# Local attention in eight sandwiched blocks: 96 queries on the partitions, or two blocks of 64 with the row sums from the exponent

## The chip, the cores and the metric

One Trainium2 chip, all 8 of its cores. Core c computes batch element c (512 tokens of 128 features) with its own copy of all weights; the cores exchange nothing. The metric is the device time of one execution in microseconds, that of the slowest core.

## The reference

Eight sub-blocks run one after the other, each inside a normalisation and a residual. The change touches the two blocks of local attention: the first has 6 layers of 16 heads with a window of 32, the second 2 layers of 8 heads with a window of 64. A layer, cut to what matters (H heads, 64 values a head, window w):

```python
h = shift_tokens(x)                              # upper half of the features comes from the token before
q, k, v = split(h @ Wqkv)
q, k = l2norm(q) * qs, l2norm(k) * ks
q, k = rotary(q, scale), rotary(k, 1 / scale)
# query i sees keys i-w .. i
sim = einsum('...ie,...je->...ij', q, k) * 8.0
attn = softmax(where(mask, -max, sim))
x = x + einsum('...ij,...je->...ie', attn, v) @ Wo
h = layernorm(shift_tokens(x))
a, g = split(h @ W1 + b1)
x = x + (a * gelu(g)) @ W2 + b2
```

All is float32; only the mask is bfloat16.

## The kernel before, in words

`local_layers` builds both local-attention blocks, here called the first stage (`l0ffn`, 6 layers, window 32) and the second stage (`l1ffn`, 2 layers, window 64). A layer is done in two chunks of 256 tokens (`TC`), so there are 12 chunks in the first stage and 4 in the second. Each engine has a list of work written out by hand; engines meet at semaphores (`PE.at(i, "S", n)` is the count that stands for the scores n of chunk i).

Chunk i has these parts. Its input is turned (`turn_input`, L1113), kept on ScalarE as a rounded upper part (`keep_input`, L813) and on VectorE as the rest (`rest_of_input`, L961). Four units u, queries and keys of two tiles of 128 tokens, are projected (`project`, L1119, three passes of 512 columns per half), squared on ScalarE (L821), summed (`norms`, L971), rooted on ScalarE (`root`, L827, with its table load), rotated on VectorE (`rotate`, L984 and L990) and scaled on GpSimd (L780, L787), and turned (`turn_unit`, L1155, kept by L835). Values are projected in pieces of 512 columns, all into PSUM bank 7 (`project_values`, L1119), and each is copied by VectorE before the next may start (`keep_values`, L1015).

Attention goes in NU units of eight heads. Before, the 256 tokens are cut into blocks of QT = 128 - window queries (96, 96, 64 in the first stage: 3 blocks of 2 groups of heads, NU = 6; four blocks of 64 in the second, NU = 4). The keys of such a block are at most 128. A unit n is: the mask written into two banks by an identity matmul (L1170) and eight heads added (L1174, `scores`); the negated maximum (VectorE, `maximum`, L1004); eight exponents (ScalarE, `exponent`, L844); row sum and reciprocal (VectorE, `sums`, L1008, L1010); the multiply by the reciprocal (GpSimd, L796); eight transposes (`turn_probs`, L1184) kept by ScalarE (`keep_probs`, L851); eight matmuls with the values (`weigh_values`, L1201), kept by ScalarE (`keep_out`, L857). Rows and columns outside a block are zero, which GpSimd's fills at the stage's start provide (va and pr, L774 and L775); the other engines wait for all fills (`pads`).

The attention of chunk i is laid over the end of chunk i-1: its mixing of heads (`mix_heads`, L1210), `add_attention` (L1020), and the MLP (L1219 to L1247), which depend on one another step by step. From the scores of unit 2 on only attention is left, and the next chunk's input and projections stand between its last units. `step_of` says in which step a value piece is done, `AHEAD` where the next chunk's work begins. In every second chunk (a layer's last) ScalarE casts the next layer's weights (`upper_part`, L884) and GpSimd takes the differences (`split`, L769) and scales the tables (L760).

Of the kernel before, what the change touches and what calls it, by code (L numbers as in the profile page):

```python
# [15 lines left out]
P = 128  # L16
# [59 lines left out]
HEADS1, DEPTH1, WIN1 = 8, 2, 64  # L76
HID = int(D * 4 * 2 / 3)
# [4 lines left out]
def local_fields(heads):  # L82
# [8 lines left out]
    "l0ffn": (("tables", 4 * NT * 64), ("mask", 2 * 4 * P), ("shift", 2 * P)),  # L91
    "l1attn": (("cols", 4), ("headmask", 8), ("wq", D), ("wk", D), ("wv", 8 * D), ("bv", 8 * D)),
    "l1ffn": (("tables", 4 * NT * 64), ("mask", 2 * 4 * P), ("shift", 2 * P)),
# [575 lines left out]
def local_layers(nc, C, plan, start, name, H, DEPTH, WIN):  # L669
# [8 lines left out]
    QT = P - WIN  # L678
# [13 lines left out]
    FEW = NU // 2 - 1  # L692
    hid_rows = [min(P, HID - c * P) for c in range(HC)]
    nq = [min(QT, TC - QT * j) for j in range(W)]
    nk = [WIN + n for n in nq]
# [15 lines left out]
    mask = S.sb("mask", [P, 2, 4, P], BF16)  # L711
# [8 lines left out]
    va = S.sb("va", [P, W, INNER])  # L720
    pr = S.sb("pr", [P, 4, 8, P])
    nm, sm, rec = (S.sb(n, [P, 4, 8]) for n in ("negmax", "sm", "rec"))
    pT, aoT = S.sb("pT", [P, 2, 8, QT]), S.sb("aoT", [P, CH, TC])
# [8 lines left out]
    PADS = 7  # L732
# [4 lines left out]

    def tile(i, t):
        return i % NC * CT + t

# [3 lines left out]
    def pool(eng):  # L744
# [29 lines left out]
        nc.gpsimd.memset(va[:, :, :], 0.0).then_inc(pads, 1)  # L774
        nc.gpsimd.memset(pr[:, :, :, :], 0.0).then_inc(pads, 1)  # L775
# [14 lines left out]
        for i in range(CHUNKS):  # L790
# [3 lines left out]
            for n in range(NU):  # L794
                eng.wait_ge(*V.at(i, "rec", n))
                nc.gpsimd.tensor_tensor(pr[0:QT, n % 4], pr[0:QT, n % 4],  # L796
                                        rec[0:QT, n % 4, :].unsqueeze(2).to_broadcast([QT, 8, P]),
                                        ALU.mult).then_inc(*G(i, "probs", n))
                if (i + 1) % NC == 0 and i + 1 < CHUNKS:
                    if n in (1, 2):  # L800
                        split((i + 1) // NC, n - 1)
                    if n == NU - 3:
                        tables((i + 1) // NC)
                    if n == NU - 1:
                        split((i + 1) // NC, 2)

    def act(eng):
# [29 lines left out]
        def exponent(i, n):  # L837
# [4 lines left out]
            for h in range(8):  # L842
                o = h % 4 * P
                nc.scalar.activation(pr[0:QT, n % 4, h, :], ps[0:QT, 2 * (n % 2) + h // 4, o:o + P], ACT.Exp,  # L844
                                     bias=nm[0:QT, n % 4, h:h + 1]).then_inc(*A(i, "exp", n, h))

        def keep_probs(i, n):
# [3 lines left out]
            nc.scalar.activation(pT[:, n % 2], ps[:, 4:6, :].rearrange("p b (h n) -> p (b h) n", n=P)[:, :, 0:QT],  # L851
# [39 lines left out]
        for i in range(CHUNKS + 1):  # L891
# [30 lines left out]
            for n in range(1, NU + 3):  # L922
                if 0 <= n - 3 < FEW:
                    keep_probs(i, n - 3)
                if n < NU:
                    exponent(i, n)
# [1551 lines left out]
```

## Time and profile before

| | |
|---|---|
| runs, median | 1350.5 us (1343.0 to 1351.9, 3 runs) |
| profiled execution, own time | 1343.3 us |
| its span, slowest core | 1341.5 us |
| cores' spans | 1321.5 to 1341.5 us, granted clock 0.904 to 0.924 |
| busy share TensorE, VectorE, ScalarE, GpSimd | 80%, 68%, 53%, 49% |
| first stage | from 135 to 769 us |
| second stage | from 862 to 1050 us |

The table is of one execution, recorded by the profiler on the slowest core. A busy share is an average over eight blocks with different limits. Times of rows are us from the start of the span.

### The profile page before, as it was taken

What the parts mean: (1) busy time and instruction counts of PE and PEld (TensorE: products, weight loads), DVE (VectorE), ACT (ScalarE), POOL (GpSimd) and SP (SyncE); (2) the same over time, 40 slices, a digit from 0 to 9 for tenths busy, and PEclk for the clock granted to TensorE, in tenths of its full rate; (3) what the DMA queues carried; (4) which work ended last, traced back from release to release, by engine and by line L of the source; (5) the groups of instructions that cost most, each with busy time, mean ns of one, the idle gap of its engine ahead of it and who ended that gap; (6) DMA issues with size and microseconds to landing.
All of it is one profiled execution on the core that took longest, in us unless ns stands there. A gap on an engine that the chain in (4) does not pass through costs nothing. (4 is left out here: it accounts for less than half of the span.)

```text
span 1341.5 us, 21207 instructions; the slowest of 8 cores (1321.5 to 1341.5 us)
## 1 busy us (share of the span) xinstructions
PE 1069.0 (80%) x8001; PEld 804.9 (60%) x8001; DVE 908.5 (68%) x1779; ACT 710.8 (53%) x1716; POOL 650.9 (49%) x450
## 2 busy tenths in 40 slices
PE   6996388898899898899899779678887885875842
PEld 4774256666667667667666546546665664653632
DVE  3664477877877877787787264365665467679867
ACT  3442267777777687687676346355556350221221
POOL 1440656946936936946855135443642041738000
PEclk8898589999999999999999789868889897887975
DMA  6001100100110100100000040100000300000000
GB/s 208 1 2 36 49 1 1 50 33 1 50 33 1 50 33 1 50 33 1 1 2 1 0 135 1 62 1 1 1 1 1 138 0 0 18 1 0 0 1 8
DMA packets 4612, 34.00 MB, mean 25 GB/s; under 512 B 416, under 2 KB 1440, under 8 KB 2080
## 3 DMA queue, kind: packets, MB, share of 16 engines
q1 hardware_dynamic: 4512, 32.64, 7.1%
q8 instruction: 65, 1.06, 0.3%
q14 instruction: 35, 0.29, 0.1%
HBM read 32.38 MB, written 0.26 MB: 24 GB/s over the span
## 5 line engine op out<-in xcount | busy, mean ns | idle before, releaser
L796 POOL TENSOR_TENSOR l0ffn_pr<-l0ffn_pr,l0ffn_rec 96x1024 f32<-96x1024 f32 x72 | 136.5, 1896 | 181.7 <-DVE l0ffn_rec L1010 181.7
L844 ACT ACTIVATE l0ffn_pr<-ps,l0ffn_negmax 96x128 f32<-96x128 f32 x576 | 155.1, 379 | 34.5 <-DVE l0ffn_negmax L1004 33.9
L1119 PE MATMUL ps<-l0ffn_wqkv_upper,l0ffn_hT 128*128 128x512 f32 (+1 forms) x336 | 118.6, 435 | 36.7 <-DVE l0ffn_r L990 13.9
L780 POOL TENSOR_TENSOR l0ffn_rq<-l0ffn_rq,l0ffn_r 128x1024 f32<-128x1024 f32 x48 | 114.9, 2393 | 22.5 <-DVE l0ffn_r L990 22.5
L1004 DVE TENSOR_REDUCE l0ffn_negmax<-ps 96x8 f32<-96x1024 f32 x72 | 86.5, 1202 | 13.2 <-PE ps L1174 11.9
L1008 DVE TENSOR_REDUCE l0ffn_sm<-l0ffn_pr 96x8 f32<-96x1024 f32 x72 | 87.0, 1209 | 9.4 <-ACT l0ffn_pr L844 9.0
L787 POOL TENSOR_TENSOR l0ffn_rq<-l0ffn_rq,l0ffn_rn 128x1024 f32<-128x1024 f32 x48 | 91.4, 1904 | 3.8
L1119 PEld LDWEIGHTS ps<-l0ffn_wqkv_upper,l0ffn_hT 128*128 128x128 f32 (+1 forms) x336 | 54.7, 190 | 58.5 <-issue 25.3
L1174 PEld LDWEIGHTS ps<-l0ffn_kT,l0ffn_qT 64*96 64x96 f32 (+1 forms) x1152 | 60.7, 152 | 31.3 <-issue 31.3
L1184 PE MATMUL ps<-ident,l0ffn_pr 128*128 128x128 f32 x576 | 78.6, 280 | 0.0
L1174 PE MATMUL ps<-l0ffn_kT,l0ffn_qT 64*96 64x128 f32 (+1 forms) x1152 | 75.7, 271 | 0.0
L851 ACT ACTIVATE l0ffn_pT<-ps 128x768 f32<-128x768 f32 x72 | 59.0, 819 | 26.6 <-PE ps L1184 26.1
L1201 PE MATMUL ps<-l0ffn_pT,l0ffn_va 128*64 128x96 f32 x1152 | 64.8, 255 | 8.0 <-ACT l0ffn_aoT L857 7.3
L1201 PEld LDWEIGHTS ps<-l0ffn_pT,l0ffn_va 128*64 128x64 f32 x1152 | 51.4, 139 | 32.2 <-ACT l0ffn_aoT L857 15.1
L1184 PEld LDWEIGHTS ps<-ident,l0ffn_pr 128*128 128x128 f32 x576 | 64.6, 142 | 9.2 <-issue 0.2
L1119 PE MATMUL ps<-l0ffn_wqkv_lower,l0ffn_hT 128*128 128x512 f32 (+1 forms) x168 | 67.7, 403 | 0.0
L283 PE MATMUL ps<-ones,ident 128*128 128x128 f32 x288 | 46.4, 337 | 23.9 <-DVE bn_st L230 23.9
L1015 DVE COPY l0ffn_va<-ps 128x512 f32<-128x512 f32 (+1 forms) x72 | 48.5, 674 | 24.1 <-PE ps L1119 24.1
L821 ACT ACTIVATE l0ffn_squares<-ps 128x512 f32<-128x512 f32 x96 | 52.8, 613 | 20.6 <-PE ps L1119 20.6
L990 DVE TENSOR_TENSOR l0ffn_r<-ps,l0ffn_tables_scaled 128x512 f32<-128x512 f32 x96 | 61.3, 679 | 0.0
L971 DVE TENSOR_REDUCE l0ffn_n_or_least<-l0ffn_squares 128x16 f32<-128x1024 f32 x48 | 56.6, 1180 | 6.5 <-ACT l0ffn_squares L821 6.5
L283 PEld LDWEIGHTS ps<-ones,ident 128*128 128x128 f32 x288 | 45.1, 251 | 25.0 <-issue 25.0
(465 smaller groups left out, 2752.3 us busy)
## 6 DMA issues: line engine op xcount, KB each, us to landing
weights<-in_l0ffn_qkv SPq DMA_DIRECT2D x6, 1600.0 KB, 7.2
weights<-in_l0ffn_rest SPq DMA_DIRECT2D x6, 1049.0 KB, 4.9
weights<-in_l2ffn SPq DMA_DIRECT2D x1, 2288.0 KB, 10.6
weights<-in_l3attn SPq DMA_DIRECT2D x1, 2209.0 KB, 15.5
weights<-in_l2attn SPq DMA_DIRECT2D x1, 1990.0 KB, 10.8
weights<-in_l0attn SPq DMA_DIRECT2D x1, 1712.0 KB, 10.2
weights<-in_l1ffn_qkv SPq DMA_DIRECT2D x2, 832.0 KB, 12.4
weights<-in_l1ffn_rest SPq DMA_DIRECT2D x2, 793.0 KB, 14.7
```

The costliest lines, as they stand in the source:

```text
L283: nc.tensor.matmul(C.ps[:, 0, 0:P], C.ident[:, :], C.ones[:, :], start=True, stop=True)
L780: nc.gpsimd.tensor_tensor(rq[:, u], rq[:, u], r2[:, u % 2], ALU.add).then_inc(*G(i, "rot", u))
L787: nc.gpsimd.tensor_tensor(v, v, rn[:, u % 2, :].unsqueeze(2).to_broadcast([P, H, E]), ALU.mult).then_inc(*G(i, "unit", u))
L796: nc.gpsimd.tensor_tensor(pr[0:QT, n % 4], pr[0:QT, n % 4], rec[0:QT, n % 4, :].unsqueeze(2).to_broadcast([QT, 8, P]), ALU.mult).then_inc( ...
L844: nc.scalar.activation(pr[0:QT, n % 4, h, :], ps[0:QT, 2 * (n % 2) + h // 4, o:o + P], ACT.Exp, bias=nm[0:QT, n % 4, h:h + 1]).then_inc(*A ...
L990: last = nc.vector.tensor_tensor(dst[:, :, a:a + E // 2], banks[:, :, b:b + E // 2], sn[:, a:a + E // 2].unsqueeze(1).to_broadcast([P, H, ...
L1004: nc.vector.tensor_reduce(nm[0:QT, n % 4, :], s, AX, ALU.max, negate=True).then_inc(*V(i, "negmax", n))
L1008: nc.vector.tensor_reduce(sm[0:QT, n % 4, :], pr[0:QT, n % 4], AX, ALU.add).then_inc(*V(i, "sum", n))
L1119: product = nc.tensor.matmul(out, hT[:, part, at:at + n], w[:, col:col + 512], start=(k == 0), stop=(k == 2))
L1174: product = nc.tensor.matmul(ps[0:nq[j], 2 * (n % 2) + h % 2, o:o + nk[j]], qT[r:r + E, c, QT * j:QT * j + nq[j]], kT[r:r + E, c, at:at + ...
L1184: product = nc.tensor.transpose(ps[:, 4 + h // 4, h % 4 * P:(h % 4 + 1) * P], pr[:, n % 4, h, :], C.ident[:, :])
L1201: product = nc.tensor.matmul(ps[r:r + 64, 6, c:c + QT], va[:, j, v:v + E], pT[:, n % 2, h % 2 * 4 + h // 2, :], start=True, stop=True)
```

## The change

Both stages now take units of 128 query rows: a tile of 128 tokens as two blocks of BQ = 64 queries, one on partitions 0 to 63 and one on 64 to 127. Each block sees NK = 64 + window keys (96 in the first stage, 128 in the second), so the free size of scores and probabilities is NK, and NU is 4 (two tiles, two groups of heads) or 2. Values are kept for each block of 64 queries: 8 pieces of 512 columns instead of 6 in the first stage, 4 as before in the second. The exponent writes its row sum through `accum_out`; the reduction over the probabilities is gone. The fills of va and pr are gone. The lists of TensorE and ScalarE for the end of a chunk are written out anew, and GpSimd's splits and tables stand behind other units.

```diff
-    QT = P - WIN
+    NK = BQ + WIN
-    W = -(-TC // QT)
+    NB = TC // BQ
-    NU = W * HG
+    NU = CT * HG
-    AHEAD = max(NU - 1, 4)
-    PIECES = W * INNER // 512
-    step_of = [min(m + 1, AHEAD - 1) for m in range(PIECES)]
+    PIECES = 2 * NU
+    step_of = [min(m // 2, NU - 2) + 1 for m in range(PIECES)]
...
-        nc.gpsimd.memset(va[:, :, :], 0.0).then_inc(pads, 1)
-        nc.gpsimd.memset(pr[:, :, :, :], 0.0).then_inc(pads, 1)
...
                 if (i + 1) % NC == 0 and i + 1 < CHUNKS:
-                    if n in (1, 2):
-                        split((i + 1) // NC, n - 1)
-                    if n == NU - 3:
+                    if n == NU - 2:
+                        split((i + 1) // NC, 0)
                         tables((i + 1) // NC)
                     if n == NU - 1:
+                        split((i + 1) // NC, 1)
                         split((i + 1) // NC, 2)
...
             for h in range(8):
-                o = h % 4 * P
-                nc.scalar.activation(pr[0:QT, n % 4, h, :], ps[0:QT, 2 * (n % 2) + h // 4, o:o + P], ACT.Exp,
-                                     bias=nm[0:QT, n % 4, h:h + 1]).then_inc(*A(i, "exp", n, h))
+                nc.scalar.activation(pr[:, n % 4, h, :], score(n)[:, h // 4, h % 4, :], ACT.Exp,
+                                     bias=nm[:, n % 4, h:h + 1],
+                                     accum_out=sm[:, n % 4, h:h + 1]).then_inc(*A(i, "exp", n, h))
...
         def sums(i, n):
             eng.wait_ge(*A.at(i, "exp", n, 7))
-            nc.vector.tensor_reduce(sm[0:QT, n % 4, :], pr[0:QT, n % 4], AX, ALU.add).then_inc(*V(i, "sum", n))
-            eng.wait_ge(*V.last())
...
-            for h in range(8):
-                r, c, o = h % 2 * E, 4 * g + h // 2, h // 2 * P
-                product = nc.tensor.matmul(ps[0:nq[j], 2 * (n % 2) + h % 2, o:o + nk[j]],
-                                           qT[r:r + E, c, QT * j:QT * j + nq[j]],
-                                           kT[r:r + E, c, at:at + nk[j]],
-                                           start=False, stop=True, skip_group_check=True)
+            for h in range(0, 8, 2):
+                for b in (0, BQ):
+                    for k in range(2):
+                        r, c = k * E, 4 * g + h // 2
+                        product = nc.tensor.matmul(score(n)[b:b + BQ, k, h // 2, :],
+                                                   qT[r:r + E, c, t * P + b:t * P + b + BQ],
+                                                   kT[r:r + E, c, at + b:at + b + NK],
+                                                   start=False, stop=True, skip_group_check=True)
...
-            for h in range(8):
-                r, c, v = h % 2 * 64, h // 2 * QT, (8 * g + h) * E
-                product = nc.tensor.matmul(ps[r:r + 64, 6, c:c + QT], va[:, j, v:v + E],
-                                           pT[:, n % 2, h % 2 * 4 + h // 2, :], start=True, stop=True)
+            for b in range(2):
+                for h in range(8):
+                    r, o, v = h % 2 * 64, h // 2 * P + b * BQ, (8 * g + h) * E
+                    product = nc.tensor.matmul(ps[r:r + 64, 6, o:o + BQ], va[0:NK, 2 * t + b, v:v + E],
+                                               pT[0:NK, n % 2, h % 2 * 4 + h // 2, b * BQ:(b + 1) * BQ],
+                                               start=True, stop=True)
```

TensorE's list from unit 1 on, which ScalarE's follows (before, a loop over n with conditions):

```diff
+            for n in range(1, NU):
+                if n >= 2:
+                    scores(i, n)
+                pieces = [m for m in range(PIECES) if step_of[m] == n]
+                project_values(i, pieces[0])
+                if n == 3:
+                    turn_probs(i, 0)
+                project_values(i, pieces[1])
+                for m in pieces[2:]:
+                    project_values(i, m)
+            if NU > 2:
+                turn_probs(i, 1)
+            if following:
+                turn_input(i + 1)
+                project(i + 1, 0)
+            if NU > 2:
+                weigh_values(i, 0)
+            turn_probs(i, NU - 2)
+            if NU > 2:
+                weigh_values(i, 1)
+            if following:
+                project(i + 1, 1)
+            weigh_values(i, NU - 2)
+            turn_probs(i, NU - 1)
+            if following:
+                project(i + 1, 2)
+            weigh_values(i, NU - 1)
+            if following:
+                project(i + 1, 3)
```

ScalarE's, from unit 3 on: `keep_probs(0)`, exponents 3, `keep_probs(1)`, `keep_input(i + 1)`, upper part 2, `square(0)`, `keep_out(0)`, `keep_probs(2)`, `keep_out(1)`, `square(1)`, `keep_probs(3)`, `root(0)`, `keep_out(2)`, `root(1)`, `square(2)`, `keep_out(3)`, `square(3)`. On VectorE `rest_of_input(i + 1)` stands in step NU, ahead of the last unit's reciprocal; the order of the MLP's steps stays.

## Rows read from the trace of the kernel before

**Rows 1.** Busy time by stretch, one chunk of the first stage (busy us, count; clock, DMA share, GB/s).
```profile
424.00:473.00 49.00, 43.55 (x386) 33.29 (x384) 38.35 (x62) 37.22 (x91) 38.29 (x23) 1.00 0.10 34
```
**Rows 2.** Timeline of VectorE, first stage: start, us, engine, line, operation, [idle before, releaser].
```profile
403.82 1.16 DVE L984 TENSOR_TENSOR l0ffn_rq<-ps,l0ffn_tables_scaled 128x1024 f32<-128x1024 f32 x1
...
410.97 0.25 DVE L999 RECIPROCAL l0ffn_rn<-l0ffn_norm 128x16 f32<-128x16 f32 x1 [1.02 <-ACT l0ffn_norm L827]
...
414.77 0.41 DVE L1020 TENSOR_TENSOR l0ffn_yb<-y,ps 128x256 f32<-128x256 f32 x1
...
427.26 0.69 DVE L1015 COPY l0ffn_va<-ps 128x512 f32<-128x512 f32 x1 [0.28 <-PE ps L1119]
427.87 1.20 DVE L1008 TENSOR_REDUCE l0ffn_sm<-l0ffn_pr 96x8 f32<-96x1024 f32 x1
...
429.39 1.22 DVE L1004 TENSOR_REDUCE l0ffn_negmax<-ps 96x8 f32<-96x1024 f32 x1
...
436.63 0.68 DVE L1015 COPY l0ffn_va<-ps 128x512 f32<-128x512 f32 x1
```
**Rows 3.** Timeline at the starts of the first and the second stage.
```profile
139.71 2.67 POOL L774 MEMSET l0ffn_va<- 128x3072 f32 x1
142.31 3.52 POOL L775 MEMSET l0ffn_pr<- 128x4096 f32 x1
...
146.23 0.66 PE L1113 MATMUL ps<-ident,y 128*128 128x128 f32 x2 [12.80 <-POOL l0ffn_hid L776]
...
866.80 1.81 POOL L774 MEMSET l1ffn_va<- 128x2048 f32 x1
868.55 3.52 POOL L775 MEMSET l1ffn_pr<- 128x4096 f32 x1
```
**Rows 4.** Timeline of TensorE, same chunk (rows*columns of the array, moving operand).
```profile
426.28 0.71 PE L1119 MATMUL ps<-l0ffn_wqkv_upper,l0ffn_hT 128*128 128x512 f32 x2
...
430.62 1.12 PE L1174 MATMUL ps<-l0ffn_kT,l0ffn_qT 64*96 64x128 f32 x16
...
433.88 0.88 PE L1174 MATMUL ps<-l0ffn_kT,l0ffn_qT 64*64 64x96 f32 x16
...
437.45 0.68 PE L1119 MATMUL ps<-l0ffn_wqkv_upper,l0ffn_hT 128*96 128x512 f32 x2 [0.92 <-DVE l0ffn_va L1015]
...
438.28 0.88 PE L1201 MATMUL ps<-l0ffn_pT,l0ffn_va 128*64 128x96 f32 x16
439.09 1.09 PE L1184 MATMUL ps<-ident,l0ffn_pr 128*128 128x128 f32 x8
...
442.94 0.70 PE L1119 MATMUL ps<-l0ffn_wqkv_upper,l0ffn_hT 128*128 128x512 f32 x2 [0.59 <-POOL l0ffn_pr L796]
```
**Rows 5.** Timeline of ScalarE, same chunk.
```profile
424.50 2.15 ACT L844 ACTIVATE l0ffn_pr<-ps,l0ffn_negmax 96x128 f32<-96x128 f32 x8
426.51 1.05 ACT L835 ACTIVATE l0ffn_kT<-ps 128x1024 f32<-128x1024 f32 x1
...
440.22 0.81 ACT L851 ACTIVATE l0ffn_pT<-ps 128x768 f32<-128x768 f32 x1 [0.43 <-PE ps L1184]
```
**Rows 6.** Timeline of ScalarE in the block ahead of the first stage: exponents with accumulator.
```profile
35.28 0.47 ACT L484 ACTIVATE l0attn_pr<-ps,l0attn_nm 128x256 f32<-128x256 f32 x1
...
35.73 0.47 ACT L484 ACTIVATE l0attn_pr<-ps,l0attn_nm 128x256 f32<-128x256 f32 x1
```
**Rows 7.** Timelines of TensorE and ScalarE in a chunk of the second stage.
```profile
988.59 0.70 PE L1119 MATMUL ps<-l1ffn_wqkv_upper,l1ffn_hT 128*128 128x512 f32 x2 [2.10 <-POOL l1ffn_pr L796]
...
989.61 1.12 PE L1201 MATMUL ps<-l1ffn_pT,l1ffn_va 128*64 128x64 f32 x16
...
992.56 0.69 PE L1201 MATMUL ps<-l1ffn_pT,l1ffn_va 128*64 128x64 f32 x16
...
996.44 1.28 ACT L827 ACT_TABLE_LOAD   x1
```
**Rows 8.** Busy time by stretch, right behind (columns as in rows 1).
```profile
989.00:992.40 3.40, 3.40 (x27) 2.59 (x25) 2.91 (x7) 0.98 (x2) 1.89 (x1) 0.53 0.00 0
```

More of the change, by code:

```diff
@@ L921, in act @@
             keep_turned(i, 3)
[L922 to L926, printed above, removed]
[L927 to L945 removed]
+            turns = following and (i + 1) % NC == 0
+            for n in range(1, NU):
+                if n == 3:
+                    keep_probs(i, 0)
+                exponent(i, n)
+                if turns and n in (1, 2):
+                    upper_part((i + 1) // NC, n - 1)
+            if turns:
+                for x in range(min(NU - 1, 2), 2):
+                    upper_part((i + 1) // NC, x)
+            if NU > 2:
+                keep_probs(i, 1)
+            if following:
+                keep_input(i + 1)
+            if turns:
+                upper_part((i + 1) // NC, 2)
+            if following:
+                square(i + 1, 0)
+            if NU > 2:
+                keep_out(i, 0)
+            keep_probs(i, NU - 2)
+            if NU > 2:
+                keep_out(i, 1)
+            if following:
+                square(i + 1, 1)
+            keep_probs(i, NU - 1)
+            if following:
+                root(i + 1, 0)
+            keep_out(i, NU - 2)
+            if following:
+                root(i + 1, 1)
+                square(i + 1, 2)
+            keep_out(i, NU - 1)
+            if following:
+                square(i + 1, 3)
     def dve(eng):
@@ L1090, in dve @@
             for n in range(1, NU + 1):
-                if n == AHEAD and i + 1 < CHUNKS:
+                if n == NU and i + 1 < CHUNKS:
                     rest_of_input(i + 1)
@@ L1138, in project_values @@
         def project_values(i, m):
-            j, hf = divmod(m, halves)
+            j, hf = piece(m)
             have_split(i // NC, 2)
@@ L1276, in pe @@
                     gate_and_up(i - 1, c)
+            if attn and HG == 2:
+                scores(i, 1)
             if attn:
+                turn_unit(i, 3)
+            if attn and HG == 1:
                 scores(i, 1)
-                turn_unit(i, 3)
             if mlp:
@@ L2294, in position_tables @@
     for name, win in (("l0ffn", WIN0), ("l1ffn", WIN1)):
-        j, r = np.arange(P)[None, :], p[:, None]
+        j, r = np.arange(BQ + win)[None, :], p[:, None] % BQ
         seen = (j >= r) & (j <= r + win)
-        both = np.where(np.stack([seen & (j >= win), seen], 1), 0.0, NEG).astype(np.float32)
+        both = np.where(np.stack([seen & ((p[:, None] >= BQ) | (j >= win)), seen], 1), 0.0, NEG).astype(np.float32)
         c[f"{name}_mask"] = np.repeat(both[:, :, None, :], 4, 2)
```

122 lines of the change are left out of this document (43 added, 79 removed).

## The prediction

> **What bounds the kernel now.** I read the page's forty slices first: the six layers of the first local-attention stage fill slices 5 to 23. The table by stretches then gives one chunk (half the tokens of one layer) as 49.0 us, with TensorE busy 43.6, VectorE 38.4 and ScalarE 37.2 of them, at full TensorE clock [rows 1]. No engine is full over a chunk, so the timelines decide. In VectorE's [rows 2] the reader is to see two stretches without a gap. From 427 on it does maximum, copy of values, row sum, reciprocal, over and over; from the next chunk's first norms on it does four lots of norm and rotation, with one wait of 1.02 us for ScalarE's root. Between them lies the serial MLP chain (attention added at 414.77, values at 427.26), 12.5 us. So the change takes work from an engine that sets the pace in half of the chunk. The same timeline at the two stages' starts shows TensorE's first transposes behind GpSimd's zero fills [rows 3].
>
> **The change, part by part.**
>
> *Zero fills.* The fills of va and pr go: 2.6 + 3.5 us in the first stage, 1.8 + 3.5 in the second, less overlaps, and everything waits for them (first transposes at 146.23, 0.5 us after the last fill) [rows 3]. ScalarE's upper parts and the last norm are over by then. **-6.1 - 5.2 = -11.3 us.** Behind them stand the GpSimd fills and tables that stay.
>
> *VectorE.* Per chunk of the first stage six row sums of 1.21 us go, six maxima of 1.20 become four of about 0.95 (768 of 1024 elements), and two copies of 0.68 are added [rows 2]: 7.3 + 3.4 + 0.4 - 1.4 = 9.8 us less. If VectorE alone set the pace, 12 chunks would give 117 us. They won't, since other chains are nearly as long.
>
> *ScalarE.* An exponent of 96x128 starts every 0.254 us now (eight in 2.01, from 424.50 to 426.51) [rows 5]. With an accumulator an extra read follows each; in the kernel's first stage such pairs of 256 elements start every 0.45 us [rows 6]. Less 160 elements of about 0.8 ns each (evictions of 1024 and 768 elements take 1.05 and 0.81 us [rows 5]) that is 0.32 for 96 elements: a unit takes 2.56 instead of 2.01, but there are four, not six: 10.2 against 12.1 us. Bounds: 0.45 each (14.4 us), and 0.22, the shorter exponent alone.
>
> *TensorE.* Transposes go from 48 to 32 a chunk. Eight take 0.85 to 1.1 us: about -1.9. Two more value pieces of 0.80: +1.6. Weighing: now eight heads of 96 columns in 0.81; then 16 matmuls of 64. Eight of 64 columns take 0.62 to the next block in the second stage (row of 0.69 [rows 7]), 16 then 1.09: 4.4 instead of 4.9. Scores: two masks 0.53, then 0.40 to 0.43. The heads: 16 records (a float32 matmul leaves two) of 128 columns take 1.12 us, of 96 columns 0.88 [rows 4], so 0.0825 us a matmul of 96 columns. That is with two heads side by side on the two halves of the rows; the weighing shows the same price with the two halves of the columns (128x64, 96 columns, 0.88). The new 16 matmuls alternate over both. Nearest row: 16 x 0.0825 = 1.32, a unit 1.78. If the two halvings multiply: 0.66, a unit 1.13. Each halving is in the rows, the product isn't. I take 1.13, and keep 1.78 for a rival. The Trainium skill, "TensorEngine Tiling (Array Packing)", section "Tiling Modes", says that the array in 64x64 mode is four independent tiles; by this rule it is 1.13, by the row of pairs 1.78, and no run here has four.
>
> *The order, which decides.* I walk a chunk of the first stage on the clock of the rows; the MLP chain up to ScalarE's exponents at 424.50 stays. A value piece reaches its copy 0.98 us after its start (426.28, 427.26 [rows 2, 4]), and the next may start 0.82 after the copy's (copy at 436.63, piece at 437.45 [rows 4]), since all go through bank 7: 1.80 us apart, of which 0.80 is work. Before, six pieces were interleaved with scores and transposes. Now eight go: V0 425.8, V1 427.6, scores 2 428.4, V2 429.6, V3 431.4, scores 3 432.2, V4 433.3, transposes 0 434.1, V5 435.1, V6 436.9, V7 438.7, transposes 1 439.5, input 440.4. ScalarE isn't later: exponents 0 end 427.1, 1 430.5, 2 434.1 (with two casts of upper parts), 3 start 436.2 and end 438.8. Then the copy of transposes 1 (1.13 after their start, as 439.09 and 440.22 [rows 4, 5]) 440.7 to 441.6; keep_input, which is now queued behind it, to 442.4; the rest of the input, and the first projection 1.0 after: **443.4, against 442.94 now** [rows 4]. The 9.8 us of VectorE are spent up to here: it now waits in the place where it was full.
>
> From there TensorE's queue is the path: projection 1.57, weighing 1.09, transposes 0.90, weighing 1.09, projection 1.57, weighing 1.09 (with 0.1 for a wait), transposes to copy 1.13, copy 0.93, load of the root's table 1.28 [rows 7], root and reciprocal 0.4: the second unit's rotation starts 11.05 after the first projection. Now it starts 9.9 after it (403.82 + 49.05 - 442.94 [rows 2, 4]). +1.1. Then the remaining three units of VectorE's norms and rotations: 9.96 to add_attention against 10.95 (403.82 to 414.77), since turned queries 0 are copied in time and the 1.02 wait goes: -0.9. Sum 0.5 + 1.1 - 0.9 = **+0.7 us a chunk.** GpSimd's splits now stand behind its third and fourth multiply (second split over at 447.4, wanted at 448.1): no cost, but if it is 1 us late, it is 1 us in five of eleven chunks.
>
> *Clock.* TensorE is now idle for 1.0 us after each of V5 and V6 and for 2.7 us before the projection. The second stage of before is idle likewise ahead of its first projection (2.10 us at 988.59 [rows 7]), and right behind it the granted clock was 0.53 for 3.4 us [rows 8], a weighing took 1.12 instead of 0.69 [rows 7]. That is the lower of the two levels, 1.2 GHz. Half speed over 3.4 us is 1.7 us, all on the path here. Not every chunk will have it: I take 1.2. Bounds 0 and 3.4 (two such stretches). Chunk: **+1.9, eleven times +21.**
>
> *Last chunk of the first stage.* No projections between: transposes 1 at 735.5, weighings and copies in turn, heads mixed from 746.3 instead of 752.7; the clock was low there too. I take **-5.5**.
>
> *Second stage* (two units of 128 rows instead of four of 64). Exponents 2 x 2.76 against 4 x 2.03. Value pieces at 976.3, 978.1, 979.9, 981.7, then the input at 982.5 and the first projection at 984.7, against 988.59 [rows 7]: -3.9. Behind it two transposes and weighings instead of four: projection 0.8, transposes 0.9, projection 0.8, copy 0.95, weighing 1.1, transposes 1.13, copy 0.95, and the table load ends at 992.2; now it starts at 996.44 [rows 7] and ends at 997.7: -5.5. Another 1.2 goes, since the mixing no longer waits for the fourth output, so -6.7. The clock stretches there stay or grow: -5.7 taken, three times, and -3.5 in its last chunk (31.1 against 34.7 for the mixing): **-20.6.**
>
> Sum: -11.3 + 21 - 5.5 - 20.6 = **-16.4 us.** The profiled execution took 1343.3 (span 1341.5), so 1326.9; the median of the runs is 7.2 above it, so 1334.
>
> **The rivals.** *A: heads run only in pairs.* The three scores units on the path cost 0.65 more each: 1.9 a chunk, 21 us: 1355. For it: no row has more than two side by side. Against: rows and columns each halve by themselves. *B: the clock.* Two low stretches in each chunk, before the projection and in it, 3.4 instead of 1.2 us: +24, 1358, slower. The place is from V5 to the copy of transposes 3; above 2.7 us a chunk it decides. For it: [rows 8]; against: the whole first stage now runs at full clock [rows 1], and the value pieces in between are work. By the Trainium skill, "TensorE: Matmul & The Clock Gate", section "HAM oscillation", idle gaps throttle the array again in each turn of a loop; that is B in every chunk. *A and B together:* 1379. *C: the chain of copies doesn't bind.* If values come through faster than by the 1.80 steps, ScalarE sets the first projection, at 440.9, 2.5 earlier: -27, 1307. Against it: a step of 1.8 is in both stages' rows. *D: the accumulator doesn't save:* at 0.45 an exponent, ScalarE's four units take 4.2 us more and it is last instead of the copies (about 442 to 443 for the copy of transposes 1, +1.5 a chunk): 1350.
>
> **How the numbers follow.** Forecast 0.40, A 0.20, B 0.13, A and B 0.10, C 0.12, D 0.05. Predicted 1334. The range 1306 to 1366 holds all but A and B together and a part of C. About 1%, 13.5 us, is what a measurement tells from no change: 1337 and 1364. Of the forecast's chance some two thirds lie below 1337, with C: 0.40. A, D, the rest of the forecast and part of B: 0.38. A and B, the rest of B: 0.22.
>
> **What would show it.** In the page after: exponents start every 0.32 us with a read behind each; a scores unit 1.1 (or 1.8: A); the last three value pieces 1.8 apart; the first projection about 3 us after the input's transposes; chunks of about 50.9 us in the first stage and 35 in the second; about one clock stretch a chunk; VectorE near 30 us a chunk and waiting. Wrong would be: chunks below 48 us, pieces closer than 1.7, or a first stage in which ScalarE never waits.

## The result, and the profile after

The kernel is slower: 1388.6 us median (1379.7 to 1394.7, 4 runs) against 1351.2 of before (4 runs), ratio 1.030 with a 95% interval of 1.0185 to 1.0416. So it is slower beyond the interval; whether by more than 2% the interval leaves open. Forecast were 1334 us (1306 to 1366). Medians are over all runs of a kernel; ratios, here and below, leave disturbed runs out and compare with runs of the kernel before on the same chip, so differences between experiments are taken from the ratios (0.01 is 13.5 us) or from the profiles.

The profiled execution has a span of 1392.9 us, against 1341.5. The page after, its busy shares and its granted clock in forty slices:

```profile
span 1392.9 us, 22072 instructions; the slowest of 8 cores (1368.8 to 1392.9 us)
...
PE 1057.1 (76%) x8521; PEld 796.3 (57%) x8521; DVE 771.4 (55%) x1651; ACT 667.2 (48%) x1844; POOL 560.9 (40%) x414
...
PEclk8998789999999999899877769967788798888975
```

VectorE fell from 68% to 55%, as intended, and every share is lower: the engines wait more. The clock line falls to 7 from slice 21 on; before that it can't tell, since 0.90 and 1.00 are both a 9. So stretches are needed. `add_mlp` writes the sum that ends a chunk. Its starts, as one row for each stage (core 0 before, core 6 after, the slowest of each; "first and last start"), divide the time:

```profile
L1048 DVE TENSOR_TENSOR y<-l0ffn_yb,ps x12: 420/422/422, 229.3 to 769.4; 128x256 f32<-128x256 f32 x12
L1048 DVE TENSOR_TENSOR y<-l1ffn_yb,ps x4: 421/422/422, 935.9 to 1049.8; 128x256 f32<-128x256 f32 x4
```
```profile
L1058 DVE TENSOR_TENSOR y<-l0ffn_yb,ps x12: 420/421/422, 226.2 to 807.4; 128x256 f32<-128x256 f32 x12
L1058 DVE TENSOR_TENSOR y<-l1ffn_yb,ps x4: 420/422/423, 982.5 to 1101.7; 128x256 f32<-128x256 f32 x4
```

Up to the first sum -3.1 us, from the first to the last sum of the first stage +41.1 (581.2 against 540.1, eleven chunks of the twelve), from there to the last sum of the second stage +13.9 (294.3 against 280.4), the rest -0.5: +51.4, the difference of the spans.

One chunk of the first stage, core 6, cut where the granted clock changes (columns as in [rows 1]):

```profile
384.10:402.30 18.20, 12.16 (x114) 7.46 (x113) 9.03 (x17) 12.39 (x60) 5.08 (x4) 1.00 0.19 60
402.30:405.70 3.40, 3.40 (x38) 2.52 (x37) 0.98 (x1) 1.26 (x3) 0.80 (x1) 0.50 0.00 0
405.70:416.20 10.50, 8.24 (x124) 6.65 (x122) 6.43 (x11) 7.61 (x13) 4.16 (x2) 0.99 0.01 2
416.20:423.00 6.80, 6.32 (x24) 5.66 (x25) 4.60 (x9) 2.41 (x5) 6.42 (x4) 0.52 0.01 2
423.00:437.70 14.70, 13.45 (x149) 11.23 (x148) 8.69 (x19) 8.82 (x22) 6.44 (x4) 1.00 0.01 2
```

The chunk takes 53.6 us, where before [rows 1] it took 49.0 at full clock. Ten of its 53.6 us are at the lower of TensorE's two levels (1.2 of 2.4 GHz). TensorE's timeline of the same chunk shows what stood ahead of each fall, and what the work inside cost:

```profile
385.66 0.68 PE L1126 MATMUL ps<-l0ffn_wqkv_upper,l0ffn_hT 128*96 128x512 f32 x2 [0.87 <-DVE l0ffn_rec L1021]
...
386.85 0.89 PE L1182 MATMUL ps<-l0ffn_kT,l0ffn_qT 64*64 64x96 f32 x32
...
395.12 0.68 PE L1126 MATMUL ps<-l0ffn_wqkv_upper,l0ffn_hT 128*96 128x512 f32 x2 [0.87 <-DVE l0ffn_va L1026]
...
396.90 0.67 PE L1126 MATMUL ps<-l0ffn_wqkv_upper,l0ffn_hT 128*96 128x512 f32 x2 [0.87 <-DVE l0ffn_va L1026]
...
398.51 0.38 PE L1120 MATMUL ps<-ident,y 128*128 128x128 f32 x2
401.42 0.71 PE L1126 MATMUL ps<-l0ffn_wqkv_upper,l0ffn_hT 128*128 128x512 f32 x2 [2.52 <-issue]
...
403.50 1.98 PE L1210 MATMUL ps<-l0ffn_pT,l0ffn_va 96*64 96x64 f32 x32
...
406.55 1.15 PE L1210 MATMUL ps<-l0ffn_pT,l0ffn_va 96*64 96x64 f32 x32
...
414.61 1.15 PE L1210 MATMUL ps<-l0ffn_pT,l0ffn_va 96*64 96x64 f32 x32 [1.83 <-ACT l0ffn_norm L830]
416.68 1.19 PE L1126 MATMUL ps<-l0ffn_wqkv_upper,l0ffn_hT 128*128 128x512 f32 x2 [0.92 <-DVE l0ffn_r L1003]
...
421.08 4.56 PE L1220 MATMUL ps<-weights,l0ffn_aoT 128*128 128x128 f32 x32
...
455.02 0.70 PE L1126 MATMUL ps<-l0ffn_wqkv_upper,l0ffn_hT 128*128 128x512 f32 x2 [2.52 <-issue]
...
456.58 1.15 PE L1210 MATMUL ps<-l0ffn_pT,l0ffn_va 96*64 96x64 f32 x32
```

The scores' 32 records take 0.89 us: four products side by side, so rival A is out. The value pieces come 1.8 apart, the projection 2.9 after the input's transposes, as forecast. Then come two falls of the clock, one behind 2.52 us of idle time and one behind 1.83 and in the next gap of 0.92: the same weighing takes 1.98 and 1.15 us. The last two rows are of the chunk behind it. There the first projection waits for the same 2.52 us, yet the clock does not fall and the weighing takes 1.15. So the falls alternate: on most cores every second chunk has both of them (10.2 us at the lower level, 53.6 us long), and those between have the second alone (6.8 us, 52.2 us long).

In the second stage the row that was not forecast stands in the timelines of TensorE, ScalarE and VectorE (core 4):

```profile
1005.73 0.62 PE L1161 MATMUL ps<-ident,l1ffn_rq 128*128 128x128 f32 x4
1011.63 0.63 PE L1176 MATMUL ps<-l1ffn_mask,ident_bf 128*128 128x512 bf16 x1 [5.28 <-ACT l1ffn_kT L838]
1012.19 1.99 PE L1182 MATMUL ps<-l1ffn_kT,l1ffn_qT 64*64 64x128 f32 x32
1014.10 2.62 PE L1257 MATMUL ps<-weights,l1ffn_hid 128*128 128x128 f32 x12
```
```profile
1006.42 1.28 ACT L846 ACT_TABLE_LOAD   x1
1007.71 0.37 ACT L846 ACTIVATE l1ffn_pr<-ps,l1ffn_negmax 128x128 f32<-128x128 f32 x1
...
1010.47 0.64 ACT L838 ACTIVATE l1ffn_kT<-ps 128x512 f32<-128x512 f32 x1
1015.50 0.37 ACT L846 ACTIVATE l1ffn_pr<-ps,l1ffn_negmax 128x128 f32<-128x128 f32 x1 [4.40 <-DVE l1ffn_negmax L1016]
```
```profile
1014.24 1.23 DVE L1016 TENSOR_REDUCE l1ffn_negmax<-ps 128x8 f32<-128x1024 f32 x1 [7.33 <-PE ps L1182]
```

The reader is to see four transposes of keys (1005.73) that end near 1006.3, but whose copy to `kT` starts at 1010.47 only: on ScalarE it is queued behind the table load and all eight exponents of unit 0. TensorE waits for it, and behind the scores of unit 1 stands `down`, which ends the chunk. In the kernel before that copy was queued behind the exponents too (transposes at 974.61, copy at 977.06), and it did little harm:

```profile
973.06 0.59 PE L1170 MATMUL ps<-l1ffn_mask,ident_bf 128*128 128x512 bf16 x2
...
974.61 0.66 PE L1155 MATMUL ps<-ident,l1ffn_rq 128*128 128x128 f32 x4
975.10 1.50 PE L1247 MATMUL ps<-weights,l1ffn_hid 128*128 128x128 f32 x12
...
977.81 0.59 PE L1170 MATMUL ps<-l1ffn_mask,ident_bf 128*128 128x512 bf16 x2 [0.51 <-ACT l1ffn_kT L835]
```
```profile
977.06 0.60 ACT L835 ACTIVATE l1ffn_kT<-ps 128x512 f32<-128x512 f32 x1
```

Unit 1 of before was queries 64 to 127, whose keys are all in the first tile, so its scores stood ahead of the last transposes. Only unit 2 needs the second tile, and it came behind `down`. Unit 1 of after is the second tile. The two versions of `scores` in the kernels have it in plain sight, in the wait for `qkT`: `2 * ((QT * j + nq[j] - 1) // P) + 1` is 1 for j = 1, `2 * t + 1` is 3 for t = 1.

### The profile page after: what moved, and what is told of

The parts are those of the page before. It is cut to its first block and busy times, and to the rows that moved or that the text cites. A ratio compares the mean times of both kernels' runs of the same rounds, so it can differ in the third digit from the quotient of the medians.

```text
span 1392.9 us, 22072 instructions; the slowest of 8 cores (1368.8 to 1392.9 us)
## 1 busy us (share of the span) xinstructions
PE 1057.1 (76%) x8521; PEld 796.3 (57%) x8521; DVE 771.4 (55%) x1651; ACT 667.2 (48%) x1844; POOL 560.9 (40%) x414
## 3 DMA queue, kind: packets, MB, share of 16 engines
q8 instruction: 69, 1.13, 0.3%
## 5 line engine op out<-in xcount | busy, mean ns | idle before, releaser
L1126 PE MATMUL ps<-l0ffn_wqkv_upper,l0ffn_hT 128*96 128x512 f32 (+1 forms) x384 | 147.3, 469 | 85.0 <-issue 24.9
L799 POOL TENSOR_TENSOR l0ffn_pr<-l0ffn_pr,l0ffn_rec 128x768 f32<-128x768 f32 x48 | 70.5, 1470 | 213.4 <-DVE l0ffn_rec L1021 213.4
L1126 PEld LDWEIGHTS ps<-l0ffn_wqkv_upper,l0ffn_hT 128*96 128x96 f32 (+1 forms) x384 | 64.8, 199 | 124.0 <-issue 68.8
L846 ACT ACTIVATE l0ffn_pr<-ps,l0ffn_negmax 128x96 f32<-128x96 f32 x384 | 125.1, 372 | 5.2 <-DVE l0ffn_negmax L1016 5.0
L1026 DVE COPY l0ffn_va<-ps 96x512 f32<-96x512 f32 x96 | 65.7, 685 | 70.7 <-PE ps L1126 70.7
L846 ACT ACTIVATION_READ_ACCUMULATOR l0ffn_pr<-ps,l0ffn_negmax 128x1 f32 x384 | 91.5, 239 | 0.0
L1210 PE MATMUL ps<-l0ffn_pT,l0ffn_va 96*64 96x64 f32 x1536 | 64.5, 246 | 22.4 <-ACT l0ffn_norm L830 19.9
L1210 PEld LDWEIGHTS ps<-l0ffn_pT,l0ffn_va 96*64 96x64 f32 x1536 | 57.6, 158 | 39.6 <-ACT l0ffn_norm L830 24.4
L284 PE MATMUL ps<-ones,ident 128*128 128x128 f32 x288 | 47.2, 342 | 23.6 <-DVE bn_st L231 23.6
L1161 PE MATMUL ps<-ident,l0ffn_rq 128*128 128x128 f32 x384 | 61.5, 313 | 3.2 <-ACT l0ffn_pr L846 2.0
L997 DVE TENSOR_TENSOR l0ffn_rq<-ps,l0ffn_tables_scaled 128x1024 f32<-128x1024 f32 x48 | 57.7, 1203 | 0.4
```

The source lines that it names most:

```text
L284: nc.tensor.matmul(C.ps[:, 0, 0:P], C.ident[:, :], C.ones[:, :], start=True, stop=True)
L799: nc.gpsimd.tensor_tensor(pr[:, n % 4], pr[:, n % 4], rec[:, n % 4, :].unsqueeze(2).to_broadcast([P, 8, NK]), ALU.mult).then_inc(*G(i, "pr ...
L846: nc.scalar.activation(pr[:, n % 4, h, :], score(n)[:, h // 4, h % 4, :], ACT.Exp, bias=nm[:, n % 4, h:h + 1], accum_out=sm[:, n % 4, h:h ...
L997: nc.vector.tensor_tensor(dst, banks, cs.unsqueeze(1).to_broadcast([P, H, E]), ALU.mult).then_inc(*V(i, "cos", u))
L1026: nc.vector.tensor_copy(va[0:NK, j, hf * 512:(hf + 1) * 512], C.bank(7, NK)).then_inc(*V(i, "va", m))
L1126: product = nc.tensor.matmul(out, hT[:, part, at:at + n], w[:, col:col + 512], start=(k == 0), stop=(k == 2))
```

## The experiments

The theory after the traces: the first stage loses by the low clock (rival B, with two falls in every second chunk and one in the others) and a little by order; the second stage loses by this one wait. Rivals: the order of the work costs it all, or the accumulator, or something that both stages share.

*Two parts of the diff undone, and the two suspected costs taken away.* **e1_down_first**, in the second stage alone:

```diff
-            exponent(i, 0)
-            keep_turned(i, 3)
+            if HG == 1: keep_turned(i, 3)
+            exponent(i, 0)
+            if HG == 2: keep_turned(i, 3)
...
-            if attn and HG == 1: scores(i, 1)
             if mlp: down(i - 1)
+            if attn and HG == 1: scores(i, 1)
```

(and on VectorE `add_mlp` ahead of `maximum(i, 1)` there).

> The changed kernel with one thing moved, in the second stage only: ScalarE keeps the turned keys of the second tile ahead of the first exponents, and TensorE does the MLP's last product (down) ahead of the scores of unit 1 (VectorE adds the MLP ahead of that unit's maximum). Theory (the wait for the second tile's keys, which the forecast had not priced, is what turned the second stage from a gain into a loss): the idle 5.28 us of TensorE before the scores of unit 1 and the 7.3 us wait of VectorE are gone, y comes some 7 us earlier in each of three chunks, the stage's chunks take 36 to 38 us instead of 41 to 45, and the whole 18 to 24 us less than the changed kernel: 1364 to 1370 where that takes 1388. Rival (the stage is long because of low-clock stretches and the longer exponents; the wait only takes cover from them): under 2 us a chunk, 1382 or more.

Measured: 1370.8 us median, ratio to before 1.0149 (1.0054 to 1.0244).

**e2_filled**, in the first stage alone, where `fill(n)` is n products of the identity that nobody reads, into a bank that is free (waits that keep it free are not shown):

```diff
+            if m in (0, 2, 5, 6): fill(3)      # behind project_values(i, m)
...
                 turn_input(i + 1)
+                fill(10)
                 project(i + 1, 0)
...
                 project(i + 1, 2)
+                fill(6)
             weigh_values(i, NU - 1)
+                fill(3)
                 project(i + 1, 3)
```

> The changed kernel with idle places of TensorE in the first stage filled by products whose result nobody reads (128x128 of the identity): three after value pieces 0, 2, 5 and 6, ten between the input's transposes and the first projection, six ahead of the last weighing and three behind it. Theory (two stretches of the lower clock in every chunk, each on the path, are worth some 3 us a chunk): the granted clock stays at its full level through the first stage but for cores slowed by something else, the second rotation starts 11.05 instead of 12.76 us after the first projection, chunks take 49.9 to 50.5 us instead of 52.9, the whole 27 to 36 us less than the changed kernel's 1388. Rival (the clock is an onlooker, the order of the work costs it all): chunks of 52 us or more, within 8 us of 1388. Third way: the filling itself brings the level of about 0.81, which some cores showed late in the first stage, earlier and on more cores; then chunks are 53 us or more on them.

Measured: 1348.2, ratio 1.0054 (1.0025 to 1.0083), 33 us less than the changed kernel by the ratios. The ten regular chunks are 50.1 to 50.2 us on all cores. The stretch of one chunk has full clock all through, and the heads are mixed in 3.74 instead of 4.56 us:

```profile
372.90:423.00 50.10, 46.20 (x505) 37.63 (x504) 29.73 (x54) 32.42 (x100) 22.89 (x12) 1.00 0.07 23
```
```profile
406.29 3.74 PE L1229 MATMUL ps<-weights,l0ffn_aoT 128*128 128x128 f32 x32
```

**e3_zero_fills** (the memsets of `va` and `pr` put back):

> The changed kernel with the zero fills of va and pr put back. Theory: the first transposes of the first stage start 6 us later (they came 6.1 earlier by the change), and the same in the second stage by some 5 us: 9 to 12 us more than the changed kernel. Rival: something else is late next at both stages' starts (the first y came only some 3.3 us earlier by the change), and the fills are worth 3 to 6 us in all.

Measured: 1394.3, ratio 1.0355 (1.0288 to 1.0421), 7 us above the changed kernel. The first sum comes at 230.9 instead of 225.9 (medians of the cores), so the first stage's fills are worth 5.0 us. The way to the last sum of the second stage is 292.0 us, 0.9 above the changed kernel's 291.1. But in that profile cores 0, 1, 6 and 7 ran at a third level of the clock up to 850 us (last section). Against e2, which has the same second stage and full or lower level there (286.8), it is 5.2 more. So the fills cost 6 to 10 us in all, and the total of 7, within the noise of these ratios, does not decide between theory and rival.

**e4_separate_sums** (no `accum_out`; a `tensor_reduce` of pr ahead of the reciprocal):

> The changed kernel with the row sums back on VectorE (a reduction of 768 or 1024 elements a unit) and no accumulator at the exponent. Theory (VectorE waits for value pieces in this part, so taking the sums from it bought little): an exponent starts every 0.22 us instead of 0.32, a unit 1.76 instead of 2.54, the reductions of about 0.95 us lie in VectorE's waits but delay some copies of values; the chunk moves by -0.5 to +1.0 us, the whole by -8 to +15. Rival (VectorE is the bound there, as the change supposes): +0.95 us a unit on the path, chunk +2 to +4, whole +25 to +50.

Measured: 1388.5, ratio 1.0322 (1.0264 to 1.0379): no difference to the changed kernel that can be told. Chunks 53.0 us, the way to the last sum of the second stage 287.0 (e2: 286.8). In this schedule the accumulator brings nothing in either stage; the theory for it is that VectorE has waits to lay the sums in.

*Which part of each.* **e5_filled_down_first** has the edits of e1 and e2.

> The changed kernel with both e1_down_first's order in the second stage and e2_filled's products in the first. Theory (the two losses lie in different stages and have different causes): the savings add, first stage 50.1 us a chunk, second stage 37 to 38: e2_filled's 1348 less 17 to 22, 1326 to 1332, faster than the kernel before by 0.7 to 1.1%. Rival (they share a cause, such as a limit on the load that the second stage then meets): 1338 or more.

Measured: 1325.7, ratio 0.9848 (0.9793 to 0.9902). The savings add.

**e7_ten_only** has only the `fill(10)` ahead of the first projection.

> The changed kernel with only the ten products between the input's transposes and the first projection. Theory (each low-clock stretch belongs to the idle time right ahead of it): the stretch behind the first projection is gone, the one behind the last projection stays: chunks of 51.0 to 51.6 us, 12 to 20 us less than the changed kernel. Rival 1 (it is the whole sparse part from the value pieces on that counts): the first stretch stays, chunks stay at 52.5 or more. Rival 2 (the second stretch is only the echo of the first): both go, chunks near 50.1, as e2_filled.

Measured: 1364.5, ratio 1.0135 (1.0072 to 1.0199). The chunks take 50.1 to 53.3 us (51.6 in the mean); in the middle of the stage 50.1 and 52.1 take turns: on core 2, from 430 to 532 us, the granted clock is below full speed in one stretch only, 459 to 467 us, which begins with the second rotation of the longer chunk; none is left behind a first projection. So the ten products took away the first fall. They also took the second one from some of the chunks: on core 2 three of 50.1 us have no low stretch at all, though TensorE is idle for the same 1.83 us ahead of the last weighing. Idle time ahead is common to all the falls, but the same idle time also stands without one, and what decides between the two is open.

**e8_keys_first** has of e1 only ScalarE's order.

> The changed kernel with ScalarE keeping the turned keys of the second tile ahead of the first exponents in the second stage, and nothing else; TensorE's order stays. Theory: scores of unit 1 no longer wait for the exponents, which was 3 to 5 us of TensorE's time ahead of down; 3 to 4.5 us a chunk less, the whole 10 to 17 us less than the changed kernel, so most of what e1_down_first gave. Rival (down's place behind the scores is what costs): under 5 us in all.

Measured: 1353.1, ratio 1.0067 (1.0032 to 1.0103). From the last sum of the first stage to that of the second it takes 261.2 us, e1 261.4, the changed kernel 291.1 (e2, whose second stage is the same and had no third level, 286.8): the copy's place costs 26 to 30 us, and `down`'s place nothing. Its copy now follows the transposes, and TensorE waits 0.99 instead of 5.28 us:

```profile
988.35 0.60 ACT L838 ACTIVATE l1ffn_kT<-ps 128x512 f32<-128x512 f32 x1
988.96 1.28 ACT L846 ACT_TABLE_LOAD   x1
```
```profile
989.30 0.38 PE L1179 MATMUL ps<-l1ffn_mask,ident_bf 128*128 128x512 bf16 x1 [0.99 <-ACT l1ffn_kT L838]
989.61 1.10 PE L1185 MATMUL ps<-l1ffn_kT,l1ffn_qT 64*64 64x128 f32 x32
990.64 1.60 PE L1260 MATMUL ps<-weights,l1ffn_hid 128*128 128x128 f32 x12
```

The expectation was too small (31 us less by the ratios, not 10 to 17), and the rows above offer a reason: the 5 us of waiting ran through two more waits, 7.33 us of VectorE and 4.40 of ScalarE, and `down` and the scores behind it ran at low clock (2.62 against 1.60 us, 1.99 against 1.10). That e1 took more than e8 in the whole lies outside the second stage: two of its cores came 11 us late to the first sum (237.5 instead of 226), and behind the second stage six of its cores took 298 to 299 us, where the median of e8 is 288.4, in code that is the same. In both places the late cores were granted 0.81 of the clock for long stretches, a third level that e8's profile does not have (last section).

*What binds the first stage once the clock is up.* **e6_two_value_banks** is e5 without the products behind value pieces, and with the pieces of the first stage alternating between two banks (so that the next input's transposes and all weighings now wait for the last piece, not shown):

```diff
+    def value_bank(m):
+        return 7 - m % HG
...
-            if m >= 1:
-                eng.wait_ge(*V.at(i, "va", m - 1))
+            if m > HG - 1:
+                eng.wait_ge(*V.at(i, "va", m - HG))
```

> e5_filled_down_first with the first stage's value pieces alternating between PSUM banks 7 and 6 and waiting for the copy of the piece before last, and without the products behind value pieces (the nineteen further on stay). Theory (the order term of the forecast: pieces 1.80 apart through one bank, 0.80 of it work, set the first projection): pieces come 0.8 to 1.3 us apart, the first projection 2 to 3.2 us earlier, a first-stage chunk 47 to 48.2 us, eleven times: 1300 to 1310. Rival (ScalarE's exponents and copies are as late as the pieces): under 0.7 us a chunk, 1320 or more.

Measured: 1288.0, ratio 0.9576 (0.9512 to 0.9640), 12 us below the range expected. The chunks, 47.8 and 46.8 us in turn, lie in theirs; the first sum came 4.0 us earlier than in e5 and the last chunk was 4.6 us shorter, which the expectation had left out. Three of its pieces, 0.8 and 1.0 apart instead of 1.8:

```profile
415.65 0.71 PE L1136 MATMUL ps<-l0ffn_wqkv_upper,l0ffn_hT 128*96 128x512 f32 x2
...
416.44 0.63 PE L1136 MATMUL ps<-l0ffn_wqkv_upper,l0ffn_hT 128*96 128x512 f32 x2
...
417.47 0.68 PE L1136 MATMUL ps<-l0ffn_wqkv_upper,l0ffn_hT 128*96 128x512 f32 x2 [0.17 <-DVE l0ffn_va L1032]
```

**e9_before_two_banks** does the same to the kernel before (pieces 1 and 3 in bank 6):

> The kernel before with value pieces 1 and 3 of the first stage in PSUM bank 6, the others in bank 7, each waiting for the copy of the piece that was last in its bank. Theory (before the change VectorE sets the pace from the scores of unit 2 on and its six pieces lie between other work; the chain through one bank binds only in the changed kernel with its eight pieces in a row): chunks stay within 0.4 us of 49.3, the whole within 5 us of the kernel before. Rival (one bank for the values costs both kernels alike): 1.5 us a chunk or more, 1325 or less.

Measured: 1333.4, ratio 0.9952 (0.9933 to 0.9970). Chunks 48.9 instead of 49.3 us. Before, the chain through the bank was worth 0.4 us a chunk; in the changed order 2.8 (50.1 to 47.3; e6 also lacks the twelve products behind pieces, but without any products the step is much the same, from 52.9 in e8 to 50.3 in e11 below).

**e10_banks_separate_sums** is e6 with e4's edit:

> e6_two_value_banks with the row sums back on VectorE and no accumulator at the exponents. In e6 ScalarE has no gap from the exponents of unit 0 to the copies of probabilities 1 and of the input, and an exponent takes it 0.32 us. Theory (with the pieces out of the way the exponents are last there, and the accumulator's read makes them longer): units take 1.76 instead of 2.54 us, four of them 3 us less on the path, until VectorE or TensorE's own work is next: 0.8 to 2 us a chunk less than e6's 47.3, the whole 8 to 22 us less. Rival (VectorE, with 3.8 us of sums more between maxima and copies, is next): within 0.5 us a chunk of e6 or above it, 1283 or more.

Measured: 1290.7, ratio 0.9630 (0.9614 to 0.9647). First-stage chunks 47.2 against 47.3 us, the way from stage to stage 268.2 against 261.8. The theory fell, the rival held: the exponents are shorter, and VectorE, from the first sum on without a gap for 8 us, is next. So the accumulator is worth nothing in the first stage. The 6.4 us of the second are not its price: 3.7 of them lie in the last chunk, where the lower level grew from 3.4 to 10.2 us, while the mixing of heads began 1.2 us later (core 4 of each). In the changed order (e4 against e2) the second stage shows no difference, and in the order of e6 its price there is open.

**e11_banks_unfilled** is e6 without the nineteen products:

> e6_two_value_banks without the nineteen products that nobody reads. Theory (the closer value pieces leave no idle time up to the input's transposes, but the 2.5 us ahead of the first projection and the 1.8 ahead of the last weighing stay): low-clock stretches in at least every second chunk, 1.0 to 3 us a chunk more than e6, the whole 1298 to 1320. Rival (without the gaps between the pieces the clock stays up by itself): within 4 us of e6's 1288.

Measured: 1317.3, ratio 0.9830 (0.9802 to 0.9859). Most chunks take 48.8 to 51.5 us, 50.3 in the mean: the low clock costs 3.0 us a chunk here too, with the value pieces close together. So the clock falls without the gaps between pieces, and products in the two idle places at the projections are enough to keep it up (e6).

**e12_casts_later** is e6 with the cast of the second part moved, in both stages, and with the products in both stages:

```diff
-                if turns and n in (1, 2):
-                    upper_part((i + 1) // NC, n - 1)
+                if turns and n == 1:
+                    upper_part((i + 1) // NC, 0)
...
                 keep_input(i + 1)
             if turns:
+                upper_part((i + 1) // NC, 1)
                 upper_part((i + 1) // NC, 2)
```

> e6_two_value_banks with ScalarE's second cast of the next layer's weights moved from behind the exponents of unit 2 to behind the copy of the input, and with the products that nobody reads in the second stage too (ten ahead of the first projection, six ahead of the last weighing, three behind it). Theory (the cast is on ScalarE's path ahead of the copy of the input in every second chunk, and the second stage loses 1 to 3 us a chunk to the low clock): the 47.8 us chunks become 46.8 to 47.0, the second stage's chunks of 37.4 to 38.3 become 35 to 36.5: 8 to 13 us less than e6's 1288. Rival (GpSimd's split of the second part is then late for the second projection): the 47.8 stay or grow.

Measured: ratio 0.9598 (0.9579 to 0.9617), no different from e6. The 47.8 us chunks became 47.1, nearly as expected (4 us in all), but the second stage took 265.5 instead of 261.8. By the profile the three chunks that hold the products were somewhat shorter (155.8, 37.4 and 36.1 us up to and between their sums, where e6 has 156.4, 37.7 and 37.7). The loss is in the last one, which has no products: 36.4 instead of 29.8 us, on five cores that ran 24 us of it at the lower level, while the other three took 30.7. Why the clock fell there is open.

Together (medians of the eight cores of each profile, us):

| kernel | first sum | chunk, first stage | to the last sum of the second stage | ratio |
|---|---|---|---|---|
| before | 229.3 | 49.3 | 274.6 | 1 |
| after | 225.9 | 53.3 | 291.1 | 1.030 |
| e2, filled | 223.2 | 50.1 | 286.8 | 1.005 |
| e8, keys first | 225.7 | 52.9 | 261.2 | 1.007 |
| e5, both | 222.9 | 50.1 | 260.7 | 0.985 |
| e6, and two banks | 218.9 | 47.3 | 261.8 | 0.958 |

## Why the prediction was wrong

- **Zero fills, -11.3: 6 to 10 of it.** The first transposes start at 140.12 instead of 146.23, the 6.1 us of the text. But the first sum gained less (3.4 us), and e3 prices the fills at 5.0 us in the first stage and at 0.9 to 5.2 in the second, by the profile that it is held against.
- **VectorE, ScalarE, TensorE piece by piece: right.** Exponents start every 0.32 us (eight from 382.40 to 384.9), the scores' heads take 0.89 (0.88 in [rows 4] was two side by side, for half as many products), a weighing 1.15 for 1.09, VectorE 29.7 us a chunk, 8.6 less than in [rows 1] (the text's terms add up to 9.7, it has 9.8). A scores unit with its masks is 1.25 us long (386.42 to 387.67), nearer to the 1.13 of the text than to the 1.78 of A. A and D did not come. What the Trainium skill says of four independent tiles ("TensorEngine Tiling (Array Packing)", "Tiling Modes") agrees with the 0.89.
- **The order, +0.7 a chunk: right.** With the clock up (e2) the chunk is 50.1 us, 0.8 above before. The first value piece comes at 383.84 and the first projection at 401.42, 17.58 us later; the text had 17.6. From there the second rotation was 12.76 us away (forecast 11.05), and in e2 11.31. That one bank held the pieces 1.80 apart was right too: without it e6 gained 2.8 us a chunk, so C would have needed the second bank.
- **The clock, +1.2 a chunk: too small by more than half.** This is the step that failed in the first stage. The text weighed one stretch, in some chunks. There was one in every chunk and a further one in every second, and e2 prices them: 52.9 (e8, whose first stage is that of the changed kernel, without the third level) less 50.1 is 2.8 us. That is nearly rival B (3.4), given 0.13. What its sentence lacked was the second place: it looked only from V5 to the transposes 3, and the fall that comes in every chunk is the one behind the wait for the root, 1.83 us at 414.61, and slows the last projection, a turning and the mixing of heads. This chain was walked in the text for its length, but not read for idle time. The Trainium skill's rule that idle gaps throttle the array again in each turn of a loop ("TensorE: Matmul & The Clock Gate", "HAM oscillation") agrees with the trace at this second place, behind 1.8 us of idle time; at the first place the clock fell in every second chunk only, behind the same 2.5 us.
- **Second stage, -20.6: +16.5 (274.6 to 291.1), or +12.2 without the third level (286.8, e2).** This was the step that failed in the second stage, and the larger failure: a wait left out. The step "value pieces at 976.3" took the place of `down` from the old trace, and so took it that the scores of unit 1 would start as before. Their wait had changed from the first to the second tile's keys, and those are kept behind the exponents. e8, which moves that one copy, gives 29.9 us back in the stage (26.1 from e2 to e5, both without the third level) and leaves the stage 13.4 below before: the sign was right without the wait, and the size was not (25.8 with the fills). The text took 5.7 us a chunk from rows of core 0, whose chunks there took 40.8 us with two low stretches. At full clock on both sides a chunk is 35.5 us (e8, core 1) against 37.6 (before, core 3), 2.1 less. The first projection is 3.7 us earlier, near the 3.9 of the text, but the table load ends only 3.0 earlier, where the text has 5.5, and 1.0 is lost again from `add_attention` to the sum (12.4 against 11.4 us), where TensorE still waits for the keys (0.99 us in the rows of e8 above).
- **Last chunk of the first stage, -5.5:** 40.1 to 43 us on cores without further loss, against 45.3 (median): -2 to -5.
- **One more loss of this execution:** from 690 us on some cores had a third clock, told of below; by the chunks of 57.3 against 53.6 us and a last one of 47.0 against 43.0 it cost the slowest core some 8 us in the first stage.

The two causes that were shown add up: keys 26 to 30 us (e2 to e5, e8), clock 2.8 us in each of eleven chunks, 31 (e2). That is 57 to 61 us, and e5, which has neither, is 60 below the changed kernel by the ratios: 20 faster than before where that is 40 slower. That the forecast of 1334 lies near e5's 1326 is in part luck: it holds 13 us of low clock in the first stage that e5 does not have, and 12 us of gain in the second that e5 does not have either (13.9 below before, where the text has 25.8 with the fills).

## What to carry to other kernels

When a unit of work is cut anew, write down for each unit what its waits stood for before and stand for now, and look where the producer of the new one is queued: a copy that was harmless behind the exponents held back an engine, and moving it was worth 26 to 30 us. Walk the new schedule for idle time of TensorE as well as for length: two gaps of about 2 us in a loop body of 50 cost 3 us in the mean beyond themselves, though the clock did not fall behind each of them, and products that nobody reads gave them back. Taking work from an engine shows only when the chain beside it is opened: one bank for all value pieces hid the gain in this order (2.8 us a chunk) and hid next to nothing in the old one (0.4).

## What the runs showed of the hardware

A third clock level. In the profiled run of the changed kernel cores 0, 1, 6 and 7 were granted 0.81 in long stretches from about 690 to 850 us, while the other cores of both dies ran at 1.00 or at the lower level. Two stretches of core 6, then of core 2:

```profile
697.00:700.00 3.00, 2.96 (x41) 1.71 (x39) 1.45 (x3) 2.41 (x5) 0.00 (x0) 0.81 0.00 0
712.00:730.00 18.00, 13.78 (x113) 10.33 (x110) 8.06 (x14) 8.53 (x25) 4.06 (x3) 0.75 0.00 1
```
```profile
697.00:700.00 3.00, 3.00 (x47) 2.26 (x47) 1.82 (x3) 2.97 (x6) 0.00 (x0) 1.00 0.00 0
712.00:730.00 18.00, 14.14 (x146) 10.86 (x146) 7.97 (x13) 9.56 (x27) 4.03 (x3) 0.91 0.00 1
```

In every profile that has the level it comes and goes for two neighbouring cores together (0 and 1, 2 and 3, and so on). In e1 cores 2 and 3 had it between 26 and 188 us and cores 2 to 7 between 1070 and 1243, in e2 cores 0 and 1 between 11 and 166, in e4 cores 2 to 7 and in e6 cores 2, 3, 6 and 7 behind the second stage. It costs time in code that no run changed: the late cores of e1 and e2 were some 11 to 12 us later at the first sum than their neighbours, and e6's four took 298 to 301 us behind the second stage, the other four 288 to 291. What brings it was not tried. The Trainium skill, "TensorE: Matmul & The Clock Gate", section "Seeing it yourself", tells of a limiter at 13/16 of the full clock (0.8125) that takes a whole die; the level is the one of these rows, but here it took two cores of each die, and the other two of the same die did not have it (core 2 above).

And the price of an accumulator's read behind an exponent, by the distance from one exponent to the next: 0.32 us for 96 elements, where plain exponents start every 0.22 (e10: eight from 409.28 to 411.06), and 0.34 for 128 (1007.71 to 1010.47, eight, in the rows of the second stage above).
